# Plain scores 22 slots ahead of the transposed ones, with a reordered head and later powers of two

**Profiler page.** How to read it: one execution, slowest core, us unless ns; L and a number is a source line. 1 busy time by engine, 2 the same in 40 slices (tenths; PEclk the granted TensorE clock), 3 DMA queues, 4 the chain that set the end, 5 groups by cost and what they waited for, 6 DMA issues and landing times.

```text
span 1066.0 us, 16927 instructions
## 1 busy us (share of the span) xinstructions
PE 1006.0 (94%) x5705; PEld 385.5 (36%) x5705; DVE 878.9 (82%) x1231; ACT 698.8 (66%) x1369; POOL 612.2 (57%) x907
## 2 busy tenths in 40 slices
PE   2689999999999999999999999999999999999996
PEld 1223333434333343434333343434334343433333
DVE  7897999998988889788897978888898878888630
ACT  0026677666667766676777667677766767677693
POOL 7142848467374846747484764748375574845452
PEclk8568999999999999999999999999999999999999
DMA  4520201011021111101120210212111011110000
GB/s 134 161 72 5 56 30 54 35 45 54 16 57 40 50 38 46 53 16 56 44 57 30 57 42 16 59 41 57 39 50 40 25 58 34 56 40 3 12 14 32
DMA packets 38697, 48.59 MB, mean 46 GB/s; under 512 B 18385, under 2 KB 25298, under 8 KB 38610
## 3 DMA queue, kind: packets, MB, share of 16 engines
q1 hardware_dynamic: 38466, 46.93, 15.0%
q10 hardware_dynamic: 144, 0.57, 0.2%
HBM read 33.59 MB, written 12.58 MB: 43 GB/s over the span
## 4 chain that ended last, share of the span: by engine, by line
PE 78%; DVE 16%; ACT 2%; issue 2%; DMA 2%; POOL 0%; POOLq 0%; DVEq 0%; SPq 0%
PE cps L560 21%; PE scT L548 18%; PE sc L535 18%; DVE negm L790 9%; PE misc L502 6%; PE misc L524 4%; PE misc L510 2%; PE misc L515 2%; PE misc L474 2%; DVE gt L820 1%; PE sc L548 1%; PE misc L476 1%; ACT probs L661 1%; PE misc L489 1%; DVE craw L848 1%
## 5 line engine op out<-in xcount | busy, mean ns | idle before, releaser
L790 DVE TENSOR_REDUCE negm<-sc 128x2 f32<-128x1024 f32 x512 | 606.4, 1211 | 120.0 <-PE sc L535 117.7
L661 ACT ACTIVATE probs<-scT 128x512 f32<-128x512 f32 x960 | 521.8, 595 | 234.8 <-PE scT L548 230.3
L535 PE MATMUL sc<-K,Q 72*128 72x512 bf16 x1024 | 359.8, 394 | 36.3 <-DVE negm L790 18.8
L548 PE MATMUL scT<-Q,K 75*128 75x512 bf16 x960 | 367.8, 385 | 2.5 <-ACT probs L661 2.5
L560 PE MATMUL cps<-probs,V 128*32 128x512 f32 x2048 | 275.7, 610 | 0.6 <-ACT probs L661 0.5
L548 PEld LDWEIGHTS scT<-Q,K 75*128 75x128 bf16 x960 | 94.7, 99 | 241.0 <-ACT probs L661 170.7
L1010 POOL TENSOR_TENSOR hh<-gt,up 128x352 f32<-128x352 f32 x64 | 59.6, 932 | 169.7 <-ACT up L645 108.3
L535 PEld LDWEIGHTS sc<-K,Q 72*128 72x128 bf16 x1024 | 99.4, 99 | 145.6 <-DVE negm L790 58.4
L999 POOL TENSOR_TENSOR hh<-hh,hmag 128x704 f32<-128x704 f32 x32 | 53.8, 1682 | 84.1 <-DVE hmag L745 84.1
L995 POOL TENSOR_TENSOR hh<-hh,hst 128x704 f32<-128x704 f32 x32 | 44.4, 1386 | 62.8 <-DVE hst L861 62.8
L560 PEld LDWEIGHTS cps<-probs,V 128*32 128x32 f32 x2048 | 40.4, 108 | 91.3 <-ACT probs L661 58.5
(11 more groups left out here) (122 smaller groups left out, 1039.2 us busy)
## 6 DMA issues: line engine op xcount, KB each, us to landing
Q<-q_scr SPq DMA_DIRECT2D x64, 288.0 KB
q_scr<-qp SPq DMA_DIRECT2D x64, 96.0 KB, 1.9
K<-k_scr SPq DMA_DIRECT2D x96, 48.0 KB
x_all<-x SPq DMA_DIRECT2D x16, 256.0 KB, 5.7
rep<-d_scr SPq DMA_DIRECT2D x16, 256.0 KB, 3.3
out<-ob SPq DMA_DIRECT2D x16, 256.0 KB, 2.0
k_scr<-kp SPq DMA_DIRECT2D x48, 32.0 KB
Q<-mrow SPq DMA_DIRECT2D x64, 12.0 KB
```

The costliest lines, as they stand in the source:

```text
L535: nc.tensor.matmul(sc[:, q % NS, :], Q[0:KC, par, h, t * P:t * P + P], K[0:KC, par, h // GH, :], start=True, stop=True).then_inc(s_sc, 1)
L548: nc.tensor.matmul(transposed(b, e), K[0:KM, par, g, c * P:c * P + P], Q[0:KM, par, GH * g + j, :], start=True, stop=True).then_inc(s_scT, 1)
L661: nc.scalar.activation(probs[:, e % NP, :], transposed(b, e), ACT.Exp, scale=SCALE).then_inc(s_exp, 1)
L790: nc.vector.tensor_reduce(negm[:, g, col:col + 2], sc[:, q % NS:q % NS + 2, :], AX.X, ALU.max, negate=True).then_inc(s_max, 1)
```

**Starting point.**

| what | us or share |
|---|---|
| median of 3 runs (lowest, highest) | 1064.64 (1064.33, 1066.76) |
| profiled execution: its own time | 1067.76 |
| profiled execution: its span | 1066.0 |
| PE busy | 1006.0 (94%) |
| DVE busy | 878.9 (82%) |
| ACT busy | 698.8 (66%) |
| POOL busy | 612.2 (57%) |
| chain that ended last: PE, DVE | 78%, 16% |

**Task.**

```python
xn = _layernorm(x)
# attention: q, k, v from xn with bias, rotary embedding, k and v repeated over 4 heads
scores = jnp.einsum('bthd,bshd->btsh', q, k) * scale
context = jnp.einsum('btsh,bshd->bthd', softmax(scores, axis=2), v) @ Wo.T + bo
# FFN: every operand goes through fp4_quant_dequant
scale = max(max(|block of 16|) / 6, 1e-12);  q = nearest of _GRID to block / scale
gate = fp4_linear(xn, w_gate);  h = silu(gate) * fp4_linear(xn, w_up)
return x + context + fp4_linear(h, w_down)
```

**Patch.** The plain scores run 22 slots ahead of the transposed ones instead of 32, so that the first 10 slots of step -1 have none and the first 10 slots of step 15 have some. DVE's maxima shift with them. Step -1 has its own list of units and POOL its own list of operations for it. POOL's rounding of the FFN weights waits for `s_xn` 2, batch 1's normalised rows, which DVE now makes in `prepare`; the statistics of batches 2 to 5 move to slot 8 of step -1; ACT issues the first loads of K, and issues the load of `w_ffn` after its first activation. In every step the operations that make the power of two of each number (`input_magic`, `hidden_magic`) go from slots 14 and 16 to 19 and 22, and POOL's list is reordered.

```diff
 EARLY = 6
-GROUPS = (slice(0, TT), slice(TT, EARLY * TT), slice(EARLY * TT, NB * TT))
-STAT_SLOTS = (4, 9, 19, 21, 23, 26, 30)
+GROUPS = (slice(0, TT), slice(TT, 2 * TT), slice(2 * TT, EARLY * TT), slice(EARLY * TT, NB * TT))
+STAT_SLOTS = (4, 9, 20, 23, 25, 26, 30)
 ROOT_BATCH = 3
-ROOT_FIRST, ROOT_STEPS = 6, 16
+ROOT_SLOTS = (4, 8, 9, 10, 12, 14, 16, 18, 20, 21, 23, 25, 26, 27, 30, 31)
+ROOT_STEPS = len(ROOT_SLOTS)
 ROOT = (2.0 ** 63.5) * 0.9715
...
+LAG = 22
+LAST_SCORES = SLOTS - LAG
+WEIGHTS = 16
 UNITS = {0: ("xqT", 0, 0), 2: ("gate", 0, 0), 4: ("up", 0, 0), 5: ("mT", 0, 2),
...
          29: ("out", -1, 0), 31: ("mT", 1, 1)}
+FIRST_UNITS = {13: ("xnT", 2, 0), 15: ("k", 2, 0), 17: ("q", 2, 0), 19: ("qrot", 2, 0),
+               21: ("mT", 1, 0), 23: ("v", 2, 0), 31: ("mT", 1, 1)}
 DOWN = (25, 26, 27)
...
     out = {}
-    for n, (kind, db, k) in UNITS.items():
+    for n, (kind, db, k) in (FIRST_UNITS if i == -1 else UNITS).items():
         on = STAGE[kind] in st
...
     return out
+
+
+def ended(i, n):
+
+    return i == NB or (i == NB - 1 and n > LAST_SCORES)
...
+        def in_sc(b, e):
+
+            return last_batch(b) and e >= 2 * (LAST_SCORES + 2)
+
         def transposed(b, e):
-            return sc[:, e % NS, :] if last_batch(b) else scT[:, e % 2, :]
+            return sc[:, e % NS, :] if in_sc(b, e) else scT[:, e % 2, :]
...
                           x[b].rearrange("p (t c) -> p t c", t=TT)).then_inc(s_x[b], 16)
+
+        def load_k(eng, b, par, half):
+
+            for j in range(3):
+                eng.dma_start(K[24 * j:24 * j + 24, par, 2 * half:2 * half + 2, :],
+                             bass.AP(tensor=k_scr.tensor, offset=2 * half * S,
+                                     ap=[[KV * S, HD], [32 * S, 3], [1, 2 * S]])
+                             ).then_inc(s_k[half], 16)
...
                 sp.dma_start(Q[KC:KM, par, GH * g:GH * g + GH, :], mrow[:, :]).then_inc(s_m[g], 16)
-
-            def load_k(b, par, half):
-
-                for j in range(3):
-                    sp.dma_start(K[24 * j:24 * j + 24, par, 2 * half:2 * half + 2, :],
-                                 bass.AP(tensor=k_scr.tensor, offset=2 * half * S,
-                                         ap=[[KV * S, HD], [32 * S, 3], [1, 2 * S]])
-                                 ).then_inc(s_k[half], 16)
...
                         store_k(i + 2, j)
-                    if "S" in st:
-                        sp.wait_ge(s_kw, 3 * 16)
-                        load_k(0, 0, 0)
-                        load_k(0, 0, 1)
                     for g in range(KV):
...
                         sp.wait_ge(s_kw, 3 * 16 * (i + 3))
-                        load_k(i + 2, par, 0)
+                        load_k(sp, i + 2, par, 0)
                 if "C" in st:
...
                     if "S" not in st:
-                        load_k(i + 2, par, 1)
+                        load_k(sp, i + 2, par, 1)
...
                     pe.wait_ge(s_m[g], 16 * (b + 1))
-                if last_batch(b) and e < NS:
+                if in_sc(b, e) and not in_sc(b, e - NS):
                     pe.wait_ge(s_max, 32 * NB)
                 else:
-                    ring = NS if last_batch(b) else 2
+                    ring = NS if in_sc(b, e) else 2
                     gate(pe, s_exp, TILES * b + e - ring + 1)
...
                 for n in range(0, SLOTS, 2):
-                    if "W" in st and n == SLOTS // 2:
+                    if "W" in st and n == WEIGHTS:
                         transpose_weights()
-                    for what, k in ORDER if "B" in st else LAST_ORDER:
+                    for what, k in LAST_ORDER if ended(i, n) else ORDER:
                         if what == "T" and "C" in st:
                             scoresT(i, par, 2 * n + k)
-                        if what == "s" and "B" in st and 2 * n + k >= 0:
-                            scores(i + 1, 1 - par, 2 * n + k)
+                        tile = TILES * i + 2 * (n + LAG) + k
+                        if what == "s" and 0 <= tile < NB * TILES:
+                            scores(tile // TILES, tile // TILES % 2, tile % TILES)
                         if what == "c" and "O" in st and n == 0:
...
                             prev = u if bank(u[0], u[1]) is misc else prev
-                if "B" in st:
-                    scores(i + 1, 1 - par, TILES - 1)
...
         def _(act):
-            act.dma_start(wf[:], w_ffn).then_inc(s_wf, 16)
             act.wait_ge(s_set, 1)
             nc.scalar.activation(warm[:, :], eps[:, :], ACT.Sqrt, bias=eps[:, 0:1])
+            act.dma_start(wf[:], w_ffn).then_inc(s_wf, 16)
...
                 deviation(1)
+                act.wait_ge(s_kw, 3 * 16)
+                act.wait_ge(s_ones, 7)
+                for half in range(2):
+                    load_k(act, 0, 0, half)
+                deviation(2)
+                nc.scalar.activation(warm[:, :], eps[:, :], ACT.Exp)
...
                 for n in range(SLOTS):
-                    if "W" in st and n == SLOTS // 2:
+                    if "W" in st and n == WEIGHTS:
                         copy_weights()
-                    if "C" in st and (n % 2 == 0 or "B" not in st):
+                    if "C" in st and (n % 2 == 0 or ended(i, n)):
                         exponential(i, 2 * n)
...
                             squash(us[n])
-                    if "C" in st and "B" in st and n % 2:
+                    if "C" in st and n % 2 and not ended(i, n):
                         exponential(i, 2 * n)
...
-                late = GROUPS[2]
+                late = GROUPS[3]
                 v, r, s = var[:, :], root[:, :], std_all[:, late]
...
                 else:
-                    dve.wait_ge(s_mv, 3)
+                    dve.wait_ge(s_mv, 4)
                 if k == 0:
...
-                statistics(range(2 * TT, EARLY * TT))
                 invert_deviation(1)
+                normalise(1, 1)
...
                 for n in range(SLOTS):
-                    if "B" in st and n and n % 2 == 0:
-                        maximum(i + 1, n - 1)
+                    pair = SLOTS * i + n - 1 + LAG
+                    if n % 2 == 0 and 0 <= pair < NB * SLOTS:
+                        maximum(pair // SLOTS, pair % SLOTS)
                     if "O" in st and n == 1:
...
                         take(us[n])
-                    if "B" in st and n % 2:
-                        maximum(i + 1, n - 1)
+                    if n % 2 and 0 <= pair < NB * SLOTS:
+                        maximum(pair // SLOTS, pair % SLOTS)
                     if n % 2 and n - 1 in us and us[n - 1][0] == "gate":
...
                         split_first_q()
-                    if 0 <= i < ROOT_BATCH and n in STAT_SLOTS:
+                    if i == -1 and n == 8:
+                        statistics(range(2 * TT, EARLY * TT))
+                    if i == -1 and n == 30:
+                        invert_deviation(2)
+                    if 0 <= i < 3 and n in STAT_SLOTS:
                         first = EARLY * TT + 2 * (len(STAT_SLOTS) * i + STAT_SLOTS.index(n))
                         statistics(range(first, min(first + 2, NB * TT)))
-                    if i == ROOT_BATCH and 0 <= n - ROOT_FIRST < ROOT_STEPS:
-                        root_step(n - ROOT_FIRST)
-                    if n == 2 and "A" in st:
+                    if i == ROOT_BATCH and n in ROOT_SLOTS:
+                        root_step(ROOT_SLOTS.index(n))
+                    if n == 2 and "A" in st and i != -1:
                         normalise(i + 2, par)
...
                     if "B" in st:
-                        if n == 7:
+                        if n == 6:
                             input_scales(i + 1, 1 - par)
-                        if n == 14:
+                        if n == 19:
                             input_magic(i + 1, 1 - par)
...
                             hidden_scales(i, n // 16, par)
-                        if n in (16, 28):
-                            hidden_magic(i, n // 20, par)
-
-                if "B" in st:
-                    maximum(i + 1, SLOTS - 1)
+                        if n in (22, 28):
+                            hidden_magic(i, n // 28, par)
...
             def body(i, par, st):
+                if "O" in st:
+                    mask_context(i - 1, 1)
                 if "C" in st:
                     split_max(i, 2)
-                if "O" in st:
-                    mask_context(i - 1, 1)
                 if "B" in st:
...
                     hidden(i, 0, par)
-                if "C" in st:
-                    split_max(i, 3)
-                if "F" in st:
                     hidden(i, 1, par)
...
                     split_k(i + 2)
+                if "C" in st:
+                    split_max(i, 3)
                 if "B" in st:
...
                     quotient_h(i, 0, par)
-                if "A" in st and "S" not in st:
+                if "A" in st:
                     split_q(i + 2)
...
```

(31 more changed lines are left out.)

**Predicted.** The prediction had TensorE setting the pace in full steps, DVE close behind, and other limits at start and end. It summed 1064.6 - 13.8 + 3 - 5 + 4.5 - 7 = 1046, said 1048 us as the last term was least sure, range 1035 to 1061.

**After the run.** Run time went down by 1.7%.

The changed kernel takes 1047.51 us, median of four runs (1044.30 to 1048.63), against 1065.70 for the kernel before (four runs): ratio 0.9825, 95% interval 0.9804 to 0.9846, so 18 us faster. The profiled execution took 1048.13 us, with a span of 1046.3.

The account below looks back on a forecast made before the run.

Parts of the forecast that it names:

- the three places named: The start, the end and the full steps, for each of which the prediction gave its own terms.
- Start: Before the first transposed scores: 13.8 us saved by fewer slots, 3 taken back, about 5 given back by DVE.
- ten slots at 1.38 us saved: Step -1: 10 fewer slots of plain scores, paced by DVE's maxima at 1.38 us each, save about 13.8 us.
- 3 taken back for the late split of the first maxima: Step -1: POOL's first split of a maximum stands behind the rounding of x; TensorE waits at slot 21, 3 us lost.
- 5 given back by DVE's split of q: Ahead of the scores: POOL's weight rounding no longer holds up DVE's split of the first q; about 5 us saved.
- End: Step 15: ten slots now run at the full pace, 1.93 instead of 1.48 us a slot, 4.5 us lost.
- Full steps: Over 15 steps: moved powers of two give back a quarter of the waits for maxima, 0.5 a step, about 7 us.
- The way to the other side: Each of 16 steps: POOL's split late by 1.5 us loses 24 us, full-step gain gone, about 1077; slower had chance 0.11.

**Why the prediction came close, and where its steps missed.**

The forecast was 1048 us; 1047.51 was measured. The direction and the three places named were right, the sizes of their terms less so.

**Main cause.** Two parts of the change carry most of the 18 us: the shorter distance between plain and transposed scores, and the later place of DVE's powers of two together with POOL's new list. From the one trace to the other the start became 13.4 us shorter, the 15 full steps 10.5 shorter and the end 4.2 longer. With the distance alone put back to 32 slots the kernel took 1058.56 us (10.0 us lost), and with DVE's powers of two alone put back to slots 14 and 16 it took 1057.96 (9.6 us lost). The first moves ten slots of plain scores out of step -1, which goes at the pace of DVE's maxima, into step 15, where they cost 4.2 us. The second takes the row of DVE operations ahead of the context copy apart. With POOL's new list the ordinary step (4 to 13) fell from 61.50 to 60.90 us, as TensorE's own waits for maxima from 200 to 920 us fell from 7.7 us to 0.7. In the later place the two operations that make the powers of two of x also take 0.42 and 0.43 us instead of 0.94 and 0.72, which they took beside operations of POOL. The move has a price: with the early place step 0 takes 62.11 us, with the later one 66.96. Letting POOL round the weights early again costs another 2.3 us (ratio 0.9847 against 0.9825; intervals overlap, the trace shows step 0 3.5 us later). These losses add up to more than 18, and a part put back alone meets the others' new order. With the early powers of two and POOL's new list the ordinary step was 62.11, 0.61 more than before the change, and one of DVE's operations took 1.48 us beside POOL instead of 0.53. With 32 slots the statistics of batches 2 to 5 lay among the maxima, and TensorE waited 4.24 us for them.

**Start: forecast -15.8 us, measured -13.4.** The prediction had ten slots at 1.38 us saved (13.8), 3 taken back for the late split of the first maxima, and 5 given back by DVE's split of q. DVE held by POOL was the right reading of a copy that took 2.66 us and then 0.44: with the rounding early again the same copy took 2.65. The first plain score came 6.6 us earlier; part of that was not foreseen, since the first x rows landed at 3.4 us instead of 5.5 once ACT issued its 560 KB of weights later (putting that issue back moved DVE's first statistics to 5.06). The step that missed is the 3 us taken back for POOL's late split. TensorE waited 7.24 us for it in the one place. From the first plain score to the first transposed one it took 37.1 us instead of the 33.4 that the terms give, and DVE stood idle for 5.34 in one piece. Even with that piece removed, with POOL's first split of the maxima put ahead of the rounding of x, step 0 began only 2.4 us earlier, because the DMA with the maxima was next in line.

**End: forecast +4.5 us, measured +4.2.** Ten slots at the full pace instead of the pace without plain scores; the term held.

**Full steps: forecast -7 us, measured -10.5.** The prediction took a quarter of the 26.6 us that weight loads waited for maxima, some 0.5 us a step. The ordinary step did lose 0.60, but that way of sizing it was luck: weight loads wait while TensorE multiplies, and the matmul side itself was idle for 7.7 us in 14 waits for maxima from 200 to 920 us, of which 0.7 are left, and that is 0.6 us a step. The prediction treated the 15 steps as alike, and they aren't. Step 3, with the chain of root operations spread over more slots, gained 2.2; that the spreading does it was not run by itself. Step 14, which has no projections, gained 6.4: 2.1 of that is a single wait at its end, where the first transposed scores of the last batch waited for all maxima of that batch; in the kernel after they have tiles of their own, and the wait is gone. The rest is open: the step is 57.5 to 58.5 us long in the traces with the new lists (also with the distance or the powers of two put back) and 62.8 to 64.0 in the two with POOL's old one, and nothing was run to part them. Step 0 lost 4.3: TensorE's clock fell there, as told below, and the prediction had no term for it.

**The way to the other side: forecast 1077 if POOL's split came late by 1.5 us in each step.** It did come late once, in step -1. In the full steps from 130 us on no wait of TensorE for that split shows, and the ordinary step is shorter. A slower kernel did come out of the same parts: the kernel before with the later powers of two and POOL's old list took 1082.84 us. In its trace DVE waited for a hidden product that POOL made too late, 12 times from 200 to 1000 us and 3.6 us at the longest, and the ordinary step was 61.97 us.

The Trainium skill's page "SBUF — State Buffer", section "Who interferes with whom", says that VectorE and GpSimd share a pair of SBUF ports, that an operation of VectorE with two SBUF inputs, or one in a mode that uses both ports, contends with GpSimd for it, and that in such a mode whoever issues first keeps it for the whole instruction. The traces agree: in the split of the first q the sum with two inputs took 2.24 us beside POOL's rounding and 0.69 without, the copy 2.65 and 0.43, while maxima, which read PSUM, took 1.15 to 1.23 us throughout.

**What to carry to other kernels.**

When two engines feed each other in fixed order, look for the stretch in which the follower has no gap at all, and move what nobody waits for out of it; then reorder the other engine's list to the new times, since either one without the other made the step longer (61.97 and 62.11 us against 61.50). See then which operations of the two engines run beside each other: the same operation of DVE took 0.53 or 1.48 us. Size such a gain by the idle time of the matmul side, not by the waits of its weight loads. In a pipeline that fills and drains, shift work from the filling step, where its result is waited for, into the draining one, and after removing a wait read the chain again for the next one behind it.

**What the runs showed of the hardware.**

TensorE's clock fell in the middle of the changed kernel. Windows of the kernel after (stretch; its length; busy time of PE, PEld, DVE, ACT, POOL; granted clock; DMA share; GB/s):

```profile
90.00:107.00 17.00, 16.63 (x91) 5.90 (x88) 14.59 (x21) 12.22 (x25) 10.85 (x15) 1.00 0.26 68
107.00:130.00 23.00, 20.78 (x82) 4.71 (x80) 19.45 (x38) 11.07 (x21) 15.10 (x16) 0.70 0.06 15
130.00:191.00 61.00, 60.47 (x356) 23.61 (x355) 57.15 (x91) 43.08 (x86) 34.98 (x55) 1.00 0.15 44
```

From 104 to 120 us the chain runs through DVE (maxima, statistics, powers of two), and TensorE waits five times for DVE's maxima, 2.6 us in all and 0.9 at the longest; three of the waits, 1.7 us, come before the clock falls. Plain-score matmuls that took 0.38 us take 0.63 from about 116 to 129 us: the granted clock is at its lower level of 1.2 instead of 2.4 GHz there (0.50 from 120 to 125 us). In step 0 TensorE is busy for 64.19 us with the same 308 matmuls that took 61.03 in the kernel before, so most of the 4.3 us are slower matmuls. With the powers of two put back to slots 14 and 16 the clock fell in step 0 too, after two waits of 1.3 and 0.8 us, but it was back some 3 us later:

```profile
107.00:130.00 23.00, 20.72 (x107) 5.84 (x111) 21.23 (x37) 14.97 (x29) 14.51 (x16) 0.93 0.11 34
```

That step 0 was 62.11 us long. In the six traces with the later powers of two, step 0 is 65.2 to 67.2 us long, in the two with the early ones 62.1 and 62.6. So the loss goes with the later place, and short waits in a row may cost more than their sum. What exactly sets off the fall, and how long it lasts, was not tried.

The other surprise is the load of `w_ffn`: issued from ACT it still slowed a load issued from SP (first x rows at 5.1 us with it ahead of ACT's first activation, 3.4 with it behind). The Trainium skill's page "DMA: Bandwidth & Descriptors", section "Issuing engines are not separate DMA queues", says that transfers from all issuing engines run on the same 16 DMA engines and interleave; the two traces agree.
